# An RK4 scan step with its off-path vector operations rearranged, and one of them written by way of a shared difference

### What does this kernel compute?

```python
x = x + attention_with_one_head(x, cond_2048, Wq, Wk, Wv, Wo)      # x: (8, 512, 1024)

def _derivative(q, p, drive, coupling, bias):
    i_couple = jnp.tanh(q) @ coupling.T                            # coupling: (1024, 1024)
    dq = q - q ** 3 / 3.0 - p + drive + i_couple + bias
    dp = EPSILON * (q + ALPHA - BETA * p)
    return (dq, dp)
...
def scan_fn(carry, drive):
    q, p = carry
    q, p = _rk4_step(q, p, drive, coupling, bias)                  # four derivatives, then clip of q and p
    return ((q, p), q)
(_, _), q_trace_tbn = jax.lax.scan(scan_fn, (q0, p0), drive_tbn)   # 512 steps in series, q and p: (8, 1024)
x = x + q_trace
```

### Which lines change?

The third stage's z is computed from `rise`, the difference of the second and the first stage's q, a new VectorE operation, in place of `q_part`, a scaled copy that the ScalarE made. `q_sum_r1` and `p_sum_r1` take `rise` too, with other constants. `q_sum_g0` goes from `after_rest(3)` to `until_rest(0)` behind the second `q_of`; `p_sum_g0` from `after_rest(0)` to `until_rest(1)`, in the place of `trace`; `drive_step_of` from `after_rest(0)` to `until_rest(1)` behind the second `q_of`; `q_sum_r2` from `after_rest(1)` to `until_rest(2)`, in the place of `p_sum_q2`, which goes to the place of `z_without_last`, which goes behind the second `q_of`; `p_next` from `after_rest(2)` to `until_rest(3)`, in the place of `look_ahead`, which goes to `after_rest(3)`; `trace` goes to `after_rest(2)`. In `after_rest(3)` `z_of_first` now stands ahead of `g0_of`, and the VectorE waits for the ScalarE's `square` ahead of both, where it waited for its own `clip_q` (by `side_ready`). The ScalarE's wait for `clip_q` goes to a semaphore of its own, `clipped`.

```diff
--- before.py
+++ after.py
@@ -68,12 +68,9 @@
 CURVE = single(-STEP[3] / 3)
 OFFSET = single((STEP[3] + THIRD) / CURVE)
 Q_STEP = [single(THIRD * Q_SUM[1]), single(Q_SUM[2] / Q_SUM[1])]
-Q_KEPT = 1 - THIRD - Q_STEP[0] - Q_STEP[0] * Q_STEP[1] - (CURVE * OFFSET - STEP[3] - THIRD)
-
-P_ALL = 1 + P_SUM[1] + P_SUM[2]
-
-
-Y_PART = single(1 + DT * RISE * G1[1])
+Q_KEPT = 1 - THIRD - Q_STEP[0] * Q_STEP[1] - (CURVE * OFFSET - STEP[3] - THIRD)
+
+P_ALL = 1 + P_SUM[2]
 
 CHUNKS = [(0, 3), (3, 8)]
 NCH = len(CHUNKS)
@@ -198,7 +195,7 @@
         y = state()
         y_less = state()
         q_share = state()
-        q_part = state()
+        rise = state()
 
         q_sum = [state() for k in range(3)]
         p_sum = [state() for k in range(4)]
@@ -271,9 +268,9 @@
         cubic_ready = sem("cubic_ready")
         q_share_ready = sem("q_share_ready")
         z_ready = sem("z_ready")
-        q_part_ready = sem("q_part_ready")
         side_ready = sem("side_ready")
 
+        clipped = sem("clipped")
         traced = sem("traced")
 
         def cols(t, blocks):
@@ -489,7 +486,7 @@
                         if following % 2 == 1:
                             first_part_as_now(parity, j, made)
                     if following == 0:
-                        act.wait_ge(side_ready, now)
+                        act.wait_ge(clipped, act.snap(now >> 2))
                     nc.scalar.activation(square[:, :], q_st[following][:, :], ACT.Square, scale=unit_of[1.0]).then_inc(square_ready, 1)
                     if following % 2 == 1:
                         first_part_from_forecast(1 - parity, 2.0 if following == 1 else 1.5, act.snap(made >> 1), made)
@@ -497,9 +494,6 @@
 
                         nc.scalar.activation(q_share[:, :], q_st[0][:, :], ACT.Copy, scale=Q_KEPT)\
                           .then_inc(q_share_ready, STAGES)
-
-                        nc.scalar.activation(q_part[:, :], q_st[1][:, :], ACT.Copy, scale=1 - Y_PART)\
-                          .then_inc(q_part_ready, STAGES)
                     now = made
 
 
@@ -876,15 +870,18 @@
 
             def y_of():
 
-                axpy(y[:, :], drive_p[:, :], DT / Y_PART, q_st[0][:, :]).then_inc(side_ready, 1)
+                axpy(y[:, :], drive_p[:, :], DT, q_st[0][:, :]).then_inc(side_ready, 1)
 
             def y_less_g0():
-                axpy(y_less[:, :], g0[:, :], -DT * RISE * G1[0] / Y_PART, y[:, :])
-
-            def z_of_third(now):
-
-                dve.wait_ge(q_part_ready, now)
-                axpy(z3[:, :], y_less[:, :], Y_PART, q_part[:, :]).then_inc(z_ready, 1)
+                axpy(y_less[:, :], g0[:, :], -DT * RISE * G1[0], y[:, :])
+
+            def z_of_third():
+
+                axpy(z3[:, :], rise[:, :], -DT * RISE * G1[1], y_less[:, :]).then_inc(z_ready, 1)
+
+            def rise_of_first():
+
+                V.tensor_tensor(rise[:, :], q_st[1][:, :], q_st[0][:, :], ALU.subtract)
 
             def q_sum_g0():
 
@@ -892,12 +889,10 @@
 
             def q_sum_r1():
 
-                axpy(q_sum[1][:, :], q_sum[0][:, :], DT / 2 / Q_SUM[1], q_st[1][:, :]).then_inc(side_ready, 1)
-
-            def q_sum_r2(now):
-
-                dve.wait_ge(side_ready, now)
-                axpy(q_sum[2][:, :], q_st[2][:, :], Q_STEP[1], q_sum[1][:, :])
+                axpy(q_sum[1][:, :], q_sum[0][:, :], DT / 2 / Q_SUM[1], rise[:, :])
+
+            def q_sum_r2():
+                axpy(q_sum[2][:, :], q_st[2][:, :], Q_STEP[1], q_sum[1][:, :]).then_inc(side_ready, 1)
 
             def z_without_last(now):
 
@@ -922,17 +917,16 @@
                 axpy(forecast[:, :], less_q[:, :], 1 / 3, q_st[3][:, :]).then_inc(forecast_ready, 1)
 
 
-            def g0_of(now):
-
-                dve.wait_ge(side_ready, now)
+            def g0_of():
                 axpy(g0[:, :], p_st[:, :], -BETA, q_st[0][:, :])
 
             def p_sum_g0():
 
-                axpy(p_sum[0][:, :], g0[:, :], P_SUM[0] / P_ALL, q_st[0][:, :], ALU.subtract)
+                axpy(p_sum[0][:, :], g0[:, :], P_SUM[0] / P_ALL, q_st[0][:, :], ALU.subtract)\
+                 .then_inc(side_ready, 1)
 
             def p_sum_r1():
-                axpy(p_sum[1][:, :], q_st[1][:, :], P_SUM[1] / P_ALL, p_sum[0][:, :])
+                axpy(p_sum[1][:, :], rise[:, :], P_SUM[1] / P_ALL, p_sum[0][:, :])
 
             def p_sum_q2():
                 axpy(p_sum[2][:, :], q_st[2][:, :], P_SUM[2] / P_ALL, p_sum[1][:, :])
@@ -940,15 +934,14 @@
             def p_sum_q3(made):
 
                 dve.wait_ge(q_next[NCH - 1], made)
-                axpy(p_sum[3][:, :], q_st[3][:, :], 1 / P_ALL, p_sum[2][:, :]).then_inc(side_ready, 1)
-
-            def p_next(now):
+                axpy(p_sum[3][:, :], q_st[3][:, :], 1 / P_ALL, p_sum[2][:, :])
+
+            def p_next():
+                axpy(p_raw[:, :], p_sum[3][:, :], DT / 6 * EPS * P_ALL, p_st[:, :]).then_inc(side_ready, 1)
+
+            def clip_p(now):
 
                 dve.wait_ge(side_ready, now)
-                axpy(p_raw[:, :], p_sum[3][:, :], DT / 6 * EPS * P_ALL, p_st[:, :])
-
-            def clip_p():
-
                 V.tensor_scalar(p_st[:, :], p_raw[:, :], bounds[:, 2:3], bounds[:, 3:4], ALU.max, ALU.min)
 
             def look_ahead(into, at):
@@ -961,7 +954,7 @@
             def clip_q(made):
                 dve.wait_ge(q_next[NCH - 1], made)
                 V.tensor_scalar(q_st[0][:, :], q_raw[:, :], bounds[:, 0:1], bounds[:, 1:2], ALU.max, ALU.min)\
-                 .then_inc(side_ready, 1)
+                 .then_inc(clipped, 1)
 
             def trace(at):
 
@@ -984,9 +977,7 @@
             with_first_part(0, z_first_part, z, 1).then_inc(setup, 1)
             dve.wait_ge(setup, 10)
             base_of(0, 1)
-            axpy(g0[:, :], p_st[:, :], -BETA, q_st[0][:, :]).then_inc(setup, 1)
-            dve.wait_ge(setup, 11)
-            q_sum_g0()
+            g0_of()
 
 
             def until_rest(s, now_at, now):
@@ -998,28 +989,31 @@
                 if s == 0:
                     y_of()
                 if s == 1:
-                    trace((now - 2) * (COLS // STAGES))
+                    p_sum_g0()
                 if s == 2:
-                    p_sum_q2()
+                    q_sum_r2()
                 if s == 3:
-                    look_ahead(now_at, (now + 2 * STAGES) * (COLS // STAGES))
+                    p_next()
                 q_of(s, 0, now)
                 if s == 0:
                     z_of_second()
                 if s == 1:
-                    z_of_third(now)
+                    z_of_third()
                 if s == 2:
-                    z_without_last(now)
+                    p_sum_q2()
                 if s == 3:
-                    clip_p()
+                    clip_p(now)
                 turn_product(s, 1, now)
                 rest_of(parity, 0, made)
                 q_of(s, 1, now)
                 if s == 0:
+                    q_sum_g0()
                     y_less_g0()
                 if s == 1:
                     q_sum_r1()
+                    drive_step_of(now_at)
                 if s == 2:
+                    z_without_last(now)
                     p_sum_q3(made)
                 if s == 3:
                     drive_less_p(1 - now_at)
@@ -1032,29 +1026,28 @@
                 if s == 0:
                     forecast_third(made)
                     with_first_part(1, z_first_part, z2, made)
-                    p_sum_g0()
                     cubic_of(1, made)
-                    drive_step_of(now_at)
+                    rise_of_first()
                     base_of(1, made)
                 if s == 1:
                     with_first_part(2, z_first_part, z3, made)
+                    cubic_of(2, made)
                     p_sum_r1()
-                    cubic_of(2, made)
-                    q_sum_r2(made - 1)
                     base_of(2, made)
                     less_q_of()
                 if s == 2:
                     forecast_first(made)
                     with_first_part(3, z_first_part, z_rest, made)
                     cubic_of(3, made)
-                    p_next(made - 1)
+                    trace((made - 4) * (COLS // STAGES))
                     base_of(3, made)
                 if s == 3:
-                    g0_of(made - 1)
+                    dve.wait_ge(square_ready, made)
                     z_of_first()
+                    g0_of()
                     with_first_part(0, z_first_part, z, made)
                     cubic_of(0, made)
-                    q_sum_g0()
+                    look_ahead(now_at, (made - 1 + 2 * STAGES) * (COLS // STAGES))
                     base_of(0, made)
 
             def after(now):
```

### Where does the old version spend its time?

One profiled execution on the slowest core, in us unless ns is written; L12 is line 12 of the kernel. 1 busy time (PEld: TensorE's weight loads), 2 busy tenths in 40 slices (PEclk: granted clock), 3 DMA queues, 4 the chain that ended last, 5 costly groups with the idle time before them and its releaser, 6 DMA issues.

```text
span 5645.3 us, 584273 instructions
## 1 busy us (share of the span) xinstructions
PE 4394.8 (78%) x263627; PEld 3697.3 (65%) x263627; DVE 5124.9 (91%) x31055; ACT 2677.3 (47%) x12552; POOL 5.7 (0%) x16
## 2 busy tenths in 40 slices
PE   7887777777777777777777777777777777777777
PEld 3436666666666666666666666666666666666666
DVE  5569999999999999999999999999999999999999
ACT  3334444444444444444444444444444444444444
POOL 0000000000000000000000000000000000000000
PEclk9999999999999999999999999999999999999999
DMA  5100000000000000000000000000000000000000
GB/s 221 47 16 0 0 7 0 7 0 0 7 0 7 0 7 0 7 0 0 7 0 7 0 7 0 0 7 0 7 0 7 0 0 7 0 7 0 7 0 7
DMA packets 11597, 57.06 MB, mean 10 GB/s; under 512 B 2616, under 2 KB 2616, under 8 KB 8512
## 3 DMA queue, kind: packets, MB, share of 16 engines
q1 hardware_dynamic: 11056, 55.84, 2.5%
q10 hardware_dynamic: 528, 1.05, 0.1%
HBM read 40.11 MB, written 16.78 MB: 10 GB/s over the span
## 4 chain that ended last, share of the span: by engine, by line
DVE 48%; PE 35%; issue 13%; ACT 3%; DVEq 0%; DMA 0%; SPq 0%; ACTq 0%
PE ps L634 30%; DVE xb L675 23%; DVE tanh_parts L675 7%; DVE xb L835 6%; ACT xb L444 3%; DVE xb L855 2%; DVE drive L675 2%; DVE xb L963 2%; DVE xb L952 2%; PE ps L523 2%; DVE xb L959 1%; DVE xb L913 1%; PE ps L541 1%; PE ps L578 1%; PE ps L557 1%
## 5 line engine op out<-in xcount | busy, mean ns | idle before, releaser
L634 PE MATMUL ps<-coup,tanh_parts 128*16 128x96 f16 (+1 forms) x262272 | 4047.0, 220 | 1171.7 <-DVE tanh_parts L675 877.6
L634 PEld LDWEIGHTS ps<-coup,tanh_parts 128*16 128x16 f16 x262272 | 3536.9, 89 | 1682.4 <-DVE tanh_parts L675 1197.8
L675 DVE SCALAR_TENSOR_TENSOR xb<-xb 128x64 f32<-128x64 f32 (+2 forms) x17413 | 3006.7, 210 | 110.5 <-issue 75.3
L444 ACT ACTIVATE xb<-xb 128x24 f32<-128x24 f32 (+1 forms) x4098 | 940.7, 230 | 2352.3 <-DVE xb L675 2276.4
L835 DVE STREAM_TRANSPOSE xb<-ps 128x96 f32<-128x96 f32 (+1 forms) x4096 | 1285.6, 314 | 38.8 <-PE ps L634 0.6
L675 DVE SCALAR_TENSOR_TENSOR tanh_parts<-xb,tanh_parts 128x24 f16<-128x24 f32 (+1 forms) x4098 | 704.3, 172 | 192.0 <-ACT xb L444 169.9
L493 ACT ACTIVATE xb<-xb 128x64 f32<-128x64 f32 x2048 | 499.6, 244 | 64.2
L450 ACT ACTIVATE tanh_parts<-xb 128x24 f16<-128x24 f32 (+1 forms) x2050 | 470.8, 230 | 64.6
L855 DVE SCALAR_TENSOR_TENSOR xb<-xb 128x64 f32<-128x64 f32 x2049 | 451.2, 220 | 0.0
L462 ACT ACTIVATE tanh_parts<-xb 128x24 f16<-128x24 f32 (+1 forms) x2048 | 356.8, 221 | 121.0
L456 ACT ACTIVATE xb<-xb 128x64 f32<-128x64 f32 x1024 | 262.6, 256 | 95.5 <-DVE xb L675 95.4
(11 more groups left out here) (69 smaller groups left out, 715.3 us busy)
## 6 DMA issues: line engine op xcount, KB each, us to landing
xb<-in_x SPq DMA_DIRECT2D x8, 2048.0 KB, 8.1
drive<-in_x_pt SPq DMA_DIRECT2D x8, 2048.0 KB, 24.5
out_pt<-drive SPq DMA_DIRECT2D x16, 1024.0 KB, 4.7
drive<-in_coupling_t SPq DMA_DIRECT2D x8, 512.0 KB, 11.6
mask_v<-in_cond SPq DMA_DIRECT2D x8, 132.0 KB
probs<-in_wo ACTq DMA_DIRECT2D x1, 1024.0 KB, 5.6
w_qkv<-in_wq SPq DMA_DIRECT2D x1, 64.0 KB, 3.7
w_qkv<-in_wk SPq DMA_DIRECT2D x1, 64.0 KB, 5.3
```

The costliest lines, as they stand in the source:

```text
L444: nc.scalar.activation(cols(tanh_sb, CHUNKS[j]), cols(q, CHUNKS[j]), ACT.Tanh, scale=unit_of[1.0])\
L634: last = nc.tensor.matmul(product(s, j)[SQ * g:SQ * g + ROWS, :], tanh_parts[:, s % 2, k, :], coup[:, k, part, g, n0:n1, :].rearrange("p c ...
L675: return V.scalar_tensor_tensor(out=out, in0=a, scalar=factor, in1=c, op0=ALU.mult, op1=op1)
```

### How fast was the old version?

| what | before |
|---|---|
| time, median of 3 (lowest, highest) | 5647.13 us (5646.62, 5648.41) |
| time of the profiled execution | 5647.13 us |
| its span in the profile | 5645.3 us |
| VectorE (DVE) busy | 5124.9 us, 91% |
| TensorE (PE) busy | 4394.8 us, 78% |
| ScalarE (ACT) busy | 2677.3 us, 47% |
| chain that ended last, by engine | DVE 48%, PE 35%, issue 13%, ACT 3% |
| granted TensorE clock | 0.995 of full speed |

### What was predicted before the run?

TensorE idle gaps bound it: 0.52 us set by products, longer ones by a late VectorE. Loss of 0.15 less 0.02 us without the branch, 0.15 - 0.16 with it: 0.12 us times 256, 31 us, about 5678 us, range 5645 to 5705.

### Did it help?

The edit cost 0.89% of the run time.

The changed kernel takes 5697.22 us (median; 5695.71 to 5697.99), the kernel before 5646.88 us on the same chip: a ratio of 1.0089, 95% interval 1.0072 to 1.0106, so 50 us are lost. The granted clock is 0.995 in both, and the products' own time is the same.

The account below looks back on a forecast made before the run.

Parts of the forecast that it names:

- the forecast loss of 31 us: Whole scan: 0.12 us lost per two steps, times 256, giving about 5678 us.
- The lateness of the step's first transpose: End of each step into the next: the first transpose, already late, comes about 0.15 us later.
- The wait: Behind the clip: VectorE waits for the square, so z_of_first starts near 3005.41 instead of near 3005.28, 0.13 us.
- The look-ahead: Between z_of_first and the first transpose: look_ahead reads the drive and adds about 0.03 us, an estimate.
- 0.02 us of slack: Step without the branch: about 0.02 us of slack is taken off the 0.15 us of lateness.
- The gain after the branch: After the loop's branch, every second step: fewer and cheaper VectorE operations gain 0.16 us.
- the operation less: Between the loop's branch and the transpose: one VectorE operation removed gains about 0.14 us in the branch step.
- a cheaper one in the place of the trace: Branch step: a cheaper VectorE operation where the trace stood gains some 0.02 us more.
- the copy that the ScalarE no longer makes: ScalarE's scaled copy q_part: saving it was said to lie off the path; no gain counted.
- The rival: Whole scan, from the experiments: VectorE's added operation per step, busy 5124.9 to 5229.7 us, sets the time; no chance given.

### Why was the prediction right in its direction and low in its size?

**The main cause.** The 50 us are lost to one wait: in the changed kernel the VectorE waits, at the end of each step, for the ScalarE's square before it makes the first z of the next step, which needs only the clipped q that the square is made from. The square itself is needed three operations later, by the cubic. With this wait and the order z, then g0 put into the kernel before, and no operation added, the time went from 5646.0 to 5721.64 us, and the TensorE's gap into a new step from 0.56 to 0.71 us. With the wait for the clip put back into the changed kernel, and no operation moved, it took 5604.98 us in place of 5697.22 us, and that gap was 0.52 in place of 0.77 us.

**What was right.** The prediction said that most gaps are the shortest there are, 0.52 us, set by the end of a product, so that work removed from the VectorE ahead of them gains nothing; that the first gap of a step and the one after the loop's branch are set by a late VectorE; that the wait for the square makes the first longer in every step; and that the operation removed ahead of the other pays in every second step alone. All of this is in the changed kernel's gaps: 0.77, 0.61 and 0.52 us, where 0.56, 0.82 and 0.52 us stood. The time, 5697.22 us, lies in the range, towards its upper end; the forecast loss of 31 us was 50 us.

**What was mis-sized.** Three terms of the sum, and in the third a step of the reasoning.

- The lateness of the step's first transpose was put at 0.15 us and is 0.21 us. The wait was taken as 0.13 us and made the gap 0.15 us longer when it was put into the kernel before. The look-ahead was taken as 0.03 us and costs 0.06 us: with it moved out of this stretch the kernel took 5665.45 us, 32 us less, and the gap was 0.71 us. In the kernel before this operation stands behind a transpose and takes 0.24 us; behind the cubic it takes 0.28 us. The two terms taken, 0.13 and 0.03 us, add up to 0.16 us as they stand, not 0.15 us.
- 0.02 us of slack were taken to be left in a step without the branch. There are none: the transpose's 0.21 us stand whole in the gap into the step (0.56 to 0.77 us), and the gap behind stage 0 there is 0.52 us before and after.
- The gain after the branch was put at 0.16 us, 0.14 us for the operation less and 0.02 us for a cheaper one in the place of the trace, and is 0.21 us. The operation less is worth what was said: from the first operation behind the branch to the transpose it was 0.82 us and is 0.69 us. The rest lies between the first and the second transpose, 0.63 us before and 0.55 us after. These are the branch step's rows, of the kernel before and then of the changed kernel (the rows of x2 and x3 merge operations, and the rows below them show single ones of these):

```profile
3018.87 0.28 DVE L835 STREAM_TRANSPOSE xb<-ps 128x96 f32<-128x96 f32 x1
3019.07 0.24 DVE L675 SCALAR_TENSOR_TENSOR drive<-xb,drive 128x64 f32 x1
3019.08 0.24 ACT L501 ACTIVATE xb<-xb 128x64 f32<-128x64 f32 x1
3019.23 0.35 DVE L675 SCALAR_TENSOR_TENSOR xb<-xb 128x24 f32<-128x24 f32 x2
3019.35 0.23 DVE L675 SCALAR_TENSOR_TENSOR xb<-xb 128x64 f32<-128x64 f32 x1
3019.50 0.34 DVE L835 STREAM_TRANSPOSE xb<-ps 128x160 f32<-128x160 f32 x1
```

```profile
3001.89 0.28 DVE L829 STREAM_TRANSPOSE xb<-ps 128x96 f32<-128x96 f32 x1
3002.09 0.43 DVE L669 SCALAR_TENSOR_TENSOR xb<-xb 128x64 f32<-128x64 f32 x3
3002.20 0.18 DVE L669 SCALAR_TENSOR_TENSOR xb<-xb 128x24 f32<-128x24 f32 x1
3002.30 0.22 DVE L669 SCALAR_TENSOR_TENSOR xb<-xb 128x64 f32<-128x64 f32 x1
3002.44 0.34 DVE L829 STREAM_TRANSPOSE xb<-ps 128x160 f32<-128x160 f32 x1
```

The trace held the VectorE for 0.16 us before the chunk's q could start (3019.07 to 3019.23); the operation now in its place holds it for 0.11 us (3002.09 to 3002.20). So this term is 0.05 us, not 0.02 us. And one step of the reasoning failed: the copy that the ScalarE no longer makes was called off the path. In the kernel before it ends at 3019.08 + 0.24 = 3019.32 in the branch step, and the third stage's z, which waits for it, starts at 3019.35, 0.12 us behind the q operation; in the changed kernel the z starts 0.10 us behind it, and in a step without the branch of the kernel before, where the copy ends sooner behind the q, 0.10 us too. So the copy cost about 0.02 us there. This follows from the rows; no run put the copy back alone.

So, per two steps, 2 x 0.21 - 0.21 = 0.21 us, not 0.12 us. Times 256 this is 54 us, and 50 us were measured.

**The rival.** The VectorE is busy for 91% of the span and has 511 instructions more after the change, so it is tempting to say that the added operation is what costs. It isn't: with the same operations as the changed kernel, and a wait for the clip, the kernel is 41 us faster than before. The Trainium skill ("VectorE: DVE Perf Modes", Rules for kernel authors) advises for chained VectorE operations: "Minimize op *count*, not sems". Here the time did not follow the count: the kernel with one operation more in each step is the faster one, and the choice of the event that one wait stands for was worth 92 us. The Trainium skill ("VectorE: DVE Perf Modes", The DRAIN you can't avoid) says that a VectorE operation can read stale what the one directly before it wrote, and that a semaphore or one VectorE operation in between removes this. In this kernel `rest_of` stands between the clip and z, and every run here has a wait there besides; no run shows what happens without one.

**What the moves were worth.** With the wait for the clip and the order of before (g0 first, then z), the other moves together gave 5645.25 us, a ratio of 0.9998 (0.9989 to 1.0008): what the branch step gained, 0.21 us in two steps, a first gap of 0.64 in place of 0.56 us in both steps and a longer last product gave back. With z first and the wait for the clip it is 5604.98 us. Putting z ahead of g0 is the useful part of the change, and the wait that came with it cost more than that part gains.

### What carries over to other kernels?

Let an operation wait for the event that it needs, not for a later one that happens to cover it: on an engine that works in order, a wait that some later operation must make anyway is still a delay for all that stand before that operation. Read the gaps ahead of the products one by one: a gap that has the length set by the chain itself gains nothing from work removed, and the longer ones show where an operation moved is worth its full pitch, here 0.14 us, in each pass. A share of 91% busy says nothing on which of the engine's operations are on the path.

### What did the runs show of the hardware that was not expected?

The VectorE's operations that read the drive take longer in their new places. This is the view of the drive tile, its `look_ahead` line, of the kernel before and then of the changed kernel (times, ns least/median/most):

```profile
L675 DVE SCALAR_TENSOR_TENSOR xb<-drive,xb x442: 242/244/245, 1009.6 to 5496.0; 128x64 f32<-128x64 f32 x148
```

```profile
L669 DVE SCALAR_TENSOR_TENSOR xb<-drive,xb x438: 277/279/280, 1006.2 to 5495.0; 128x64 f32<-128x64 f32 x146
```

Both are the same operation on the same tile; the first stands behind a transpose, the second behind `cubic_of`. Behind a `q_of`, in the run with `look_ahead` moved, it took 286 ns in the median. The trace operation went the same way, from 243 to 281 ns. What makes the difference wasn't tested.

The products took 4046 to 4047 us in the kernels before and after, but 4059.5 and 4077.9 us in the two kernels that have the wait for the clip in place of the square's, with g0 first and with z first, at a granted clock of 0.995 as in the others. The added time is a wait inside the product. A product takes its two chunks of tanh one after the other, and in the code the TensorE waits for the second ahead of the 49th matmul. These are the ScalarE's copy of the second chunk in a step's first product, and the TensorE from that matmul on, of the changed kernel and then of the one with the wait for the clip and z first (x20 is as far as the window reaches):

```profile
3011.02 0.24 ACT L447 ACTIVATE tanh_parts<-xb 128x40 f16<-128x40 f32 x1
3011.33 0.39 PE L628 MATMUL ps<-coup,tanh_parts 128*16 128x96 f16 x20
```

```profile
3005.22 0.24 ACT L447 ACTIVATE tanh_parts<-xb 128x40 f16<-128x40 f32 x1
3005.50 0.39 PE L628 MATMUL ps<-coup,tanh_parts 128*16 128x96 f16 x20
```

In the changed kernel the 49th matmul starts 0.67 us behind the start of its product (3010.66), when the copy has been done for 0.07 us. In the other it starts 0.70 us behind it (3004.80), right behind the copy's end at 3005.46: the product started with the shortest gap, 0.52 us, and came to the second chunk before that was ready. The last product of a step, 1.99 for 1.97 us, waits in the same place for the VectorE's `rest_of`: there the 49th matmul starts at 3002.99, 0.70 us behind the start of its product and 0.06 us behind the end of `rest_of`, and in the changed kernel 0.67 us behind the start. That `rest_of` is later because the clip ahead of it is: in both kernels, whose clip raises its semaphore by four and not by one, the clip starts 0.19 us behind the operation ahead of it, where it was 0.13 us, and the trace has a semaphore instruction between the two, once in each step, which the changed kernel doesn't have. Together (0.04 + 0.02) x 512 = 31 us, of the 32 us measured; with g0 first, only the last product is longer. Busy time counts such a wait as work.
